# First attention: fifteen value products of a head as one block in turns over four row groups

## What was changed

The two lists of value products become one. The products of the list go round the four row groups, and the whole list runs where the first part ran: after query group 6 of the next head. The semaphore that tells ScalarE and GpSimd of the finished sums is raised at the end of this block. The first product into each of the four row groups starts its accumulation.

```diff
--- before.py
+++ after.py
@@ -680,8 +680,9 @@
     VA = E + 1
     QR = 32
     LOC, SEL = (0, QR), (2 * QR, 3 * QR)
-    EARLY = [(SEL, 0, 0), (SEL, 0, 1), (SEL, 1, 0), (SEL, 1, 1), (SEL, 2, 0), (LOC, 5, 1), (LOC, 1, 0)]
-    LATE = [(LOC, 2, 0), (LOC, 6, 1), (LOC, 0, 0), (LOC, 4, 1), (LOC, 3, 0), (LOC, 7, 1), (LOC, 4, 0), (LOC, 3, 1)]
+    VALUES_IN_TURN = [(SEL, 0, 0), (SEL, 0, 1), (LOC, 1, 0), (LOC, 5, 1), (SEL, 1, 0), (SEL, 1, 1), (LOC, 2, 0),
+                      (LOC, 6, 1), (SEL, 2, 0), (LOC, 0, 0), (LOC, 4, 1), (LOC, 3, 0), (LOC, 7, 1), (LOC, 4, 0),
+                      (LOC, 3, 1)]
     SETS = 4
     with ExitStack() as ctx:
         qst = [pr.sb(ctx, f"q_stack{u}", [P, N], BF16) for u in range(SETS)]
@@ -1033,9 +1034,12 @@
                                            qst[u][0:KM, (t - 1) * P + lo:(t - 1) * P + hi], start=True, stop=True)
                     mm.then_inc(keyed.sem, 1)
 
-                def value_tiles(n, u, tiles, first):
-
-                    for i, (rows, t, h) in enumerate(tiles):
+                def sum_values(n, u):
+
+                    pe.wait_ge(cut.sem, cut.at(n))
+                    pe.wait_ge(v_ready.sem, v_ready.at(n))
+                    pe.wait_ge(taken.sem, taken.at(n - 1))
+                    for i, (rows, t, h) in enumerate(VALUES_IN_TURN):
                         out = value_ps[rows[h]:rows[h] + QR]
                         if rows == SEL:
                             lo, hi = 0, CH
@@ -1045,19 +1049,9 @@
                             lo, hi = max(t - 1, h * CH) - h * CH, min(t + 2, (h + 1) * CH) - h * CH
                             w = v_loc[u % 2][:, t]
                             x = p_loc[u % 2][:, t, (lo + h * CH - t + 1) * P:(hi + h * CH - t + 1) * P]
-                        start = first and (i < 2 or rows == LOC)
+                        start = i < len(LOC + SEL)
                         mm = pe.matmul(out[:, lo * P:hi * P], w, x, start=start, stop=not start, skip_group_check=True)
-                    return mm
-
-                def early_values(n, u):
-
-                    pe.wait_ge(cut.sem, cut.at(n))
-                    pe.wait_ge(v_ready.sem, v_ready.at(n))
-                    pe.wait_ge(taken.sem, taken.at(n - 1))
-                    value_tiles(n, u, EARLY, True)
-
-                def late_values(n, u):
-                    value_tiles(n, u, LATE, False).then_inc(summed.sem, 1)
+                    mm.then_inc(summed.sem, 1)
 
                 def step(n, u, j, left=2, values=True):
 
@@ -1072,7 +1066,7 @@
                     key_group(n, u, 3)
                     query(1, [5, 6])
                     if values:
-                        early_values(n - 1, (u - 1) % SETS)
+                        sum_values(n - 1, (u - 1) % SETS)
                     query(1, [7])
                     key_group(n, u, 4)
                     query(1, [8, 9])
@@ -1080,8 +1074,6 @@
                     query(1, [10, 11])
                     key_group(n, u, 6)
                     query(1, [12, 13, 14])
-                    if values:
-                        late_values(n - 1, (u - 1) % SETS)
                     query(1, [15])
                     if left >= 1:
                         query(2, [0, 1])
@@ -1102,8 +1094,7 @@
                         step(j * SETS + u, u, j)
                 for u in range(SETS):
                     step(HEADS - SETS + u, u, HEADS // SETS - 1, SETS - 1 - u)
-                early_values(HEADS - 1, SETS - 1)
-                late_values(HEADS - 1, SETS - 1)
+                sum_values(HEADS - 1, SETS - 1)
 
 
 def load_denominators(sp, den, w, half, row, read):
```

## The program it belongs to

```python
band = jnp.abs(idx[:, None] - idx[None, :]) <= WINDOW
attn = jnp.where(band[None, None], attn, -jnp.inf)
local_out = jnp.einsum('bhnm,bhmd->bhnd', jax.nn.softmax(attn, axis=-1), v)
...
attn_t = jnp.einsum('bhnd,bhkd->bhnk', q, k_t) * scale
topk_out = jnp.einsum('bhnk,bhkd->bhnd', jax.nn.softmax(attn_t, axis=-1), v_t)
...
attn_g = jnp.einsum('bhnd,bhgd->bhng', q, k_g) * scale
global_out = jnp.einsum('bhng,bhgd->bhnd', jax.nn.softmax(attn_g, axis=-1), v_g)
out = (local_out + topk_out + global_out) / 3.0
```

## Baseline

| | |
|---|---|
| median of 3 runs | 2873.22 us (2872.66 to 2874.01) |
| profiled execution, its own time | 2869.81 us |
| its span | 2868.1 us |
| TensorE busy (PE) | 2369.9 us, 83% |
| VectorE busy (DVE) | 1762.3 us, 61% |
| GpSimd busy (POOL) | 1319.4 us, 46% |
| ScalarE busy (ACT) | 1007.3 us, 35% |
| mean granted TensorE clock | 0.922 |

### Its profile

How to read it: one execution, slowest core, us unless ns; L and a number is a source line. 1 busy time by engine, 2 the same in 40 slices (tenths; PEclk the granted TensorE clock), 3 DMA queues, 4 the chain that set the end, 5 groups by cost and what they waited for, 6 DMA issues and landing times. The chain is left out here.

```text
span 2868.1 us, 54499 instructions
## 1 busy us (share of the span) xinstructions
PE 2369.9 (83%) x15993; PEld 1392.6 (49%) x15993; DVE 1762.3 (61%) x4403; ACT 1007.3 (35%) x1757; POOL 1319.4 (46%) x1823
## 2 busy tenths in 40 slices
PE   3585999999899993678958889999969969999667
PEld 1253444343444431455736665444426647777435
DVE  5896666676666664544556664333238768888551
ACT  2232444444444441223412222222223335555322
POOL 3546888888888872000011112344425644444331
PEclk9796999999999996798979999999978989999879
DMA  1251111111111115100012002536202234444330
GB/s 65 63 120 36 40 47 39 47 43 43 44 41 47 39 39 164 51 0 15 0 71 56 1 1 56 104 65 107 55 13 68 84 109 149 152 152 149 123 106 29
DMA packets 117293, 188.80 MB, mean 66 GB/s; under 512 B 13571, under 2 KB 41274, under 8 KB 116694
## 3 DMA queue, kind: packets, MB, share of 16 engines
q1 hardware_dynamic: 110590, 177.00, 21.8%
q10 hardware_dynamic: 6624, 10.82, 1.3%
HBM read 131.04 MB, written 56.74 MB: 65 GB/s over the span
## 5 line engine op out<-in xcount | busy, mean ns | idle before, releaser
L797 POOL TENSOR_SCALAR one_hot<-places,slot 128x256 bf16<-128x256 f32 x512 | 460.8, 920 | 13.4 <-POOL slot L794 13.4
L885 DVE CUSTOM_DVE_ANT_0 masked_scores<-banks,band_mask 128x384 bf16<-128x384 f32 (+1 forms) x512 | 253.9, 523 | 193.9 <-PE banks L992 148.8
L1733 DVE SCALAR_TENSOR_TENSOR hidden<-banks,m_b,gelu 128x512 f32<-128x512 f32 x120 | 90.1, 751 | 218.4 <-ACT gelu L1774 218.4
L1774 ACT ACTIVATE gelu<-banks,m_b 128x512 f32<-128x512 f32 x136 | 93.4, 687 | 262.5 <-PE banks L1790 262.5
L3102 ACT ACTIVATE p_windowed<-banks 128x512 f32<-128x512 f32 (+1 forms) x256 | 145.8, 570 | 98.8 <-PE banks L3172 81.5
L1049 PE MATMUL banks<-p_local,v_banded 128*32 128x384 f32 (+2 forms) x1280 | 176.5, 405 | 0.0
L3026 POOL TENSOR_SCALAR_AFFINE_SELECT p_windowed<-p_windowed 128x512 f32<-128x512 f32 x128 | 81.2, 635 | 204.5 <-ACT p_windowed L3102 204.5
L992 PE MATMUL banks<-k_stack,q_stack 72*128 72x384 bf16 (+1 forms) x512 | 143.9, 322 | 26.1 <-DVE q_stack L903 26.1
L890 DVE TENSOR_REDUCE maxima<-banks 128x2 f32<-128x512 f32 x256 | 158.7, 682 | 0.3 <-PE banks L999 0.2
L940 ACT ACTIVATE p_local<-banks 128x768 f32<-128x768 f32 x128 | 96.9, 808 | 164.0 <-PE banks L1032 164.0
L1719 POOL TENSOR_TENSOR hidden_gated<-hidden,m_gates_by_unit 128x512 f32<-128x512 f32 x60 | 75.8, 1264 | 152.7 <-DVE hidden L1733 147.4
(11 more groups left out here) (453 smaller groups left out, 5668.3 us busy)
## 6 DMA issues: line engine op xcount, KB each, us to landing
head_sums<-sums SPq DMA_DIRECT2D x128, 256.0 KB, 2.0
q_stack<-q_parts SPq DMA_DIRECT2D x128, 144.0 KB
k_stack<-k_parts SPq DMA_DIRECT2D x128, 144.0 KB
m_gates_by_unit<-turned_gates SPq DMA_DIRECT2D x4, 3840.0 KB, 25.5
gates_by_unit<-turned_gates SPq DMA_DIRECT2D x4, 3840.0 KB, 25.6
value_sums<-head_sums SPq DMA_DIRECT2D x40, 256.0 KB, 4.6
inverses<-inverse_denominators ACTq DMA_DIRECT2D x40, 256.0 KB, 4.9
q_linear<-q_parts SPq DMA_DIRECT2D x64, 144.0 KB
```

Source lines behind the costliest of these rows:

```text
L797: ins = pool.tensor_scalar(hot[u][:, t], places[:], slot8[:, t:t + 1], None, ALU.is_equal)
L885: v.tensor_tensor_reduce(out=seen[:, t, lo:hi], in0=query_ps(G_LOC[t])[:, lo:hi], in1=mask[:, lo:hi], scale=1.0, scalar=LOW, op0=ALU.add, ...
```

## On the chip

New time over old: 1.0711, so slower.

The changed kernel takes 3077.69 us, median of 4 runs (3072.69 to 3080.66), against 2872.94 us before: ratio 1.0711, 95% interval [1.0688, 1.0734]. It is 205 us slower with the same 54,499 instructions.

The account below looks back on a forecast made before the run. The row-maximum loop between TensorE and VectorE was taken to bound each head; a longer block, 64 x 0.2 = 13 us, less about 1.7 us in the last head, gave +11 us: 2884 us, range 2871 to 2906.

Parts of the forecast that it names:

- the path and the hidden block: First attention's heads: the row-maximum loop between TensorE and VectorE sets 12.8 us; the 1.92 us second value block lies hidden inside.
- the direction: Whole kernel: slower at chance 0.63, same 0.24, faster 0.13.
- the longer block: Single value block at the first place: 2.8 to 3.1 us against 2.70, likeliest 0.2 us a head, 13 us in all.
- What leaves is hidden work and gives nothing: Second value block's old place, where TensorE waits for VectorE: removing its eight products was counted as no gain.
- a lower clock: TensorE idling 2 us a head: a lower granted clock would stretch everything; named as slower than forecast, without size or chance.
- The 1.7 us that the last head was to save: Last head of the first attention, with no loop behind it: the change saves about 1.7 us.
- The way to the other side that was named: First half of each head: early sum frees ScalarE and GpSimd, 0.2 us stalls vanish, 64 x 0.25 us, giving 2858 us.

## Afterwards

### Why the prediction was wrong

**The cause of the measured outcome.** Taking the second value block away left TensorE idle for about 2.1 us in each head, while it waits for VectorE's row maxima. Behind that stretch the granted clock fell from 1.00 to 0.50 (2.4 to 1.2 GHz). In one head of the trace (702 to 713 us) it came back only near the end of the value block, after about 10 us, and in the next head after about 7 us; over the head loop it averaged 0.71. TensorE's products between the transposes of the row maxima and query group 7, which follows the value block, lie on the path that sets the time, and they stretched: from the start of the transposes to the start of group 7 the first of these heads took 11.13 us, against 7.16 before. The time went from 2872.94 to 3077.69 us, 3.2 us a head. It is shown by undoing that alone: with eight useless fp32 products in the idle stretch, of the shapes and row groups of the old block, the changed kernel took 2872.05 us at clock 1.00, 0.9995 of the time before.

**Right: the path and the hidden block; the direction by luck.** The prediction said that VectorE's row maxima and TensorE's query products set the time of a head, that the second value block lay in a stretch in which TensorE would wait for VectorE, and that its going would free nothing there. The trace after has that wait as predicted, 2.09 us where 2 us were named. The kernel became slower, as forecast, but not for the reason that the forecast was added up from: the longer block that was to cost 13 us cost nothing.

**Wrong, and the step that failed: "What leaves is hidden work and gives nothing".** The sum put the loss of work off the path at zero. It was about 205 us, because that work had kept TensorE's clock at 2.4 GHz. The prediction named a lower clock in one sentence and gave it no number and no chance of its own: 2884 us, with a range to 2906, had no room for it. A bound was to be had from the trace of before. The 7.16 us from the transposes to group 7 lie on the path. That trace has value products of 512 columns at both levels: a record takes 1.06 us at the start of the loop, where the clock read 0.50 up to 286 us, and 0.59 us at 1.00. If all of the 7.16 us stretched like this, 64 heads would lose some 360 us; this is an estimate, and an upper one.

**A case in which that bound should have had a chance.** The Trainium skill, "TensorE: Matmul & The Clock Gate", section "HAM oscillation — how this bites in real kernels", describes a loop in which TensorE waits for a DMA in every turn and falls back to the low clock in every turn. This trace agrees on the pattern: clock 0.50 behind the idle stretch of that head, 1.00 again before the next stretch. The waits in the Trainium skill's case are longer ones, for a DMA; here the clock fell behind 2.09 us.

**Wrong in size: the longer block.** The estimate put the one block at 2.8 to 3.1 us, 0.2 us a head over the first block of before, 13 us in all. At full clock it takes 2.69 us, against 2.70. The local products run beside the chain of three 512-column products on one group of rows, two passes each, and none trails behind it. This term was 0 and not 13 us, and the changed kernel with the fp32 products shows it: 2872.05 us and not 2885. The 1.7 us that the last head was to save didn't show either. In that kernel the last head's block fell to half clock on the way and took 4.3 us (1094.24 to 1098.57), against 3.5 before.

**Rivals refuted.** The turns over four row groups don't pull the clock down: the same block moved into TensorE's wait for the row maxima ran at clock 0.99 and took 2810.65 us, and the two old lists run one behind the other where the first had stood, without turns over the four groups, lost the clock as well (0.70) and took 3134.43 us. The last is 57 us slower than the change, so no cost of the turns shows.

**The way to the other side that was named**, stalls of 0.2 us in the first half of a head that would vanish because the sums are ready earlier, didn't come. The changed kernel with the fp32 products keeps the earlier sums, and VectorE waits for the local query products as before, 71.8 us against 71.9 between 500 and 900 us; the time is that of before. (64 x 0.25 us less would have been 2857 us; the prediction wrote 2858.)

### What to carry to other kernels

Before work that is hidden in another engine's wait is taken off TensorE, look how long TensorE would then stand idle, and price the path behind it at half clock: here 1.92 us of hidden work a head kept 205 us away. Where fifteen products can run as one block of 2.7 us, put the block into the wait and not on the path: run inside TensorE's wait for the row maxima it made the kernel 2.2% faster than before, and on the path, with the wait left empty, 7.1% slower.

### What the runs showed of the hardware

Behind an idle stretch of 2.09 us in a head the clock of this loop fell, and it then stayed at 0.50 through about 10 us of TensorE work (702.4 to 712.4 us of the trace). Before the change this stage had held 1.00 from 290 us on with idle stretches of 0.2 to 0.5 us, and with the block moved into the wait it held 0.99 to 1.00 although TensorE stood idle for 1.1 us in a head.

Two fillers of the stretch did not do the same: 1.90 us of bf16 products of 72 rows gave a clock of 0.93 and 2912.73 us, 1.92 us of fp32 products of 128 rows in two row groups gave 1.00 and 2872.05 us. With the bf16 products no idle stretch in the loop was longer than 0.5 us, and some heads fell to half clock all the same; so standing idle is not the whole account, and why these heads fell was not settled.

Products into four groups of 32 rows ran side by side: at clock 1.00 the block of fifteen fp32 products took 2.69 us, and the seven of the old first list had taken 2.70.
